# Flamingo-style gated cross-attention block with a quantised FFN: DVE and SyncE do the output path's steps in another order, the integer weights are made in thirds, and DVE normalises two groups

## The diff under test

- SyncE, in a step: the x load of batch i+3 and the context load go ahead of the four DMAs of `keys_low_spread`, the x load also ahead of `reciprocals_spread`, and the eight DMAs of `keys_high_spread` go to the end of the step.
- DVE, in a step: the reciprocals of batch i-2 are taken at the end of step i, instead of at the start of step i+1 after the statistics that wait for x; `values_biased` goes from after the fourth row maximum to ahead of the residual sum; `residual_statistics` from after the fifth maximum to after the first; `top_kept` goes to a place ahead of the wait for the output product.
- The integers of w1 are made in steps 3, 4 and 5, one piece in each, and those of w2 in steps 60, 61 and 62 instead of all in step 64; w2 is loaded in step 6.
- In the second stage DVE normalises groups 0 and 1, with eight operations of 128x256, and GpSimd passes the semaphores on; GpSimd starts with group 2.

```
@@ SyncE step
                 if exists(i, -3):
                     reciprocals_saved(i - 3, other)
                     odd_heads_moved(other, halved(r, turn, -3))
-                if exists(i, -3):
-                    reciprocals_spread(i - 3, other, halved(r, turn, -3))
-                if exists(i, 0):
-                    keys_low_spread(i, halved(r, turn, 0), r // 2, par, par)
-                if exists(i, 1) and r % 2 == 1:
-                    keys_high_spread(halved(r, turn, 1), ((r + 1) // 2) % 2)
                 if exists(i, -1) and exists(i, 3):
                     sp.wait_ge(xres_ready, i)
                     load_x(i + 3, slot(r, 3))
+                if exists(i, -3):
+                    reciprocals_spread(i - 3, other, halved(r, turn, -3))
                 if r % 2 == 0 and exists(i, 4):
                     sp.wait_ge(ct_lo, halved(r, turn, 2) + 1)
                     load_ctx(i + 4)
+                if exists(i, 0):
+                    keys_low_spread(i, halved(r, turn, 0), r // 2, par, par)
                 if exists(i, -2):
                     denominators(i - 2, par)
                 if exists(i, -4):
                     store(i - 4, r)
+                if exists(i, 1) and r % 2 == 1:
+                    keys_high_spread(halved(r, turn, 1), ((r + 1) // 2) % 2)
...
-                if isinstance(i, int) and i == BATCH - RING:
+                if isinstance(i, int) and i == 6:
                     sp.wait_ge(w_int, 1)
                     sp.dma_start(w2_raw, w2.rearrange("(c p) f -> p c f", p=P)).then_inc(w2_loaded, 16)
@@ GpSimd, second stage
             def step_b(g, slot, turn):
                 r = slot % 2
-                if later(g, 1):
+                if not later(g, 2):
+                    group_scalars(g + 1, slot + 1)
+                    return
+                if later(g, 2):
                     pool.wait_ge(x2b_loaded[r], 16 * turn + 16)
...
-            pool.wait_ge(var2_ready, 1)
-            pool.wait_ge(x2b_loaded[0], 16)
-            centre(0, mean2[:, 0:GT])
             pool.wait_ge(scale2_ready, 1)
             group_scalars(0, 0)
+            for g in range(2):
+                pool.wait_ge(first_scaled, g + 1)
+                pool.sem_inc(lnv_ready, 1)
+                pool.sem_inc(centred, 1)
@@ DVE
-            def integer_weights(raw, scale, recip, ints, shape):
...
+            def integer_weights(piece, raw, scale, recip, ints, shape):
+
+                if piece == 0:
+                    link(dve.tensor_reduce(scale[:], raw, AX.X, ALU.max, apply_absolute_value=True))
+                    link(dve.tensor_scalar(scale[:], scale[:], Q_EPS, 1.0 / 127.0, ALU.max, ALU.mult))
+                    link(dve.reciprocal(recip[:], scale[:]))
+                elif piece == 1:
+                    link(dve.tensor_tensor(raw, raw, recip[:].unsqueeze(2).to_broadcast(shape), ALU.mult))
+                else:
+                    round_int(ints[:], raw).then_inc(w_int, 1)
...
                 if exists(i, 2):
                     statistics(i + 2, slot(r, 2), turned(r, turn, 2), par)
                     dve.wait_ge(ln1_bn_t, QT * i + 3 * QT)
-                if exists(i, -3):
-                    reciprocal_sums(i - 3, 1 - par, halved(r, turn, -3))
+                if exists(i, -5):
+                    top_kept(i - 5, slot(r, -1))
                 if exists(i, 2):
                     aggregate(i + 2, par)
                 if exists(i, -4):
                     dve.wait_ge(xres_ready, i - 3)
                     dve.wait_ge(op_done, i - 3)
-                if exists(i, -5):
-                    top_kept(i - 5, slot(r, -1))
+                if exists(i, 1):
+                    values_biased(i + 1, slot(r, 1))
                 if exists(i, -4):
                     residual(i - 4, r)
...
-                if isinstance(i, int) and i == 3:
+                if isinstance(i, int) and 3 <= i < 6:
                     dve.wait_ge(w1_loaded, 16)
-                    integer_weights(w1_raw, s_w1, r_w1, w1_int, [P, FC, D])
-                if isinstance(i, int) and i == BATCH:
+                    integer_weights(i - 3, w1_raw, s_w1, r_w1, w1_int, [P, FC, D])
+                if isinstance(i, int) and BATCH - RING <= i < BATCH - 1:
                     dve.wait_ge(w2_loaded, 16)
-                    integer_weights(w2_raw, s_w2, r_w2, w2_int, [P, CH, FF])
+                    integer_weights(i - BATCH + RING, w2_raw, s_w2, r_w2, w2_int, [P, CH, FF])
                 for u in range(UNITS):
                     if exists(i, 0):
                         maxima(i, par, u)
+                    if u == 0 and exists(i, -4):
+                        residual_statistics(i - 4, r)
                     if u in (1, 2) and exists(i, 1):
                         queries_low(i + 1, slot(r, 1), u - 1)
-                    if u == 3 and exists(i, 1):
-                        values_biased(i + 1, slot(r, 1))
                     if u == 3 and exists(i, 2):
                         inputs_low(i + 2)
-                    if u == 4 and exists(i, -4):
-                        residual_statistics(i - 4, r)
+                if exists(i, -2):
+                    reciprocal_sums(i - 2, par, halved(r, turn, -2))
...
+            dve.wait_ge(scale2_ready, 1)
             for r in range(RING):
                 dve.wait_ge(x2_stored[r], 16 * (1 + BATCH // RING))
+
+            for g in range(2):
+                dve.wait_ge(x2b_loaded[g], 16)
+                for t in range(GT):
+                    at = g * GT + t
+                    last = dve.tensor_scalar(u_t[:, g, t], x2_t[:, g, t], mean2[:, at:at + 1], scale2[:, at:at + 1],
+                                             ALU.subtract, ALU.mult)
+                last.then_inc(first_scaled, 1)
```

More of the change, by code:

```diff
@@ L196, in build @@
         whi, wlo, sel_ready, w_int, wT_done, wT_ready = (sem(n) for n in ("whi", "wlo", "sel_ready", "w_int", "wT_done", "wT_ready"))
-        dve_chain = sem("dve_chain")
+        dve_chain, first_scaled = sem("dve_chain"), sem("first_scaled")
         ln1_bn_t, ln1_mv_t, ln1_ve_s, ln1_rstd, xn_ready, mean_negated, shift_ready, xn_second = (
```

## What the kernel has to compute

```
def _L0_xattn_ref(Q, K, V, Wq, bq, Wk, bk, Wv, bv, Wo, bo):
    q = _split_heads(Q @ Wq + bq)
    k = _split_heads(K @ Wk + bk)
    v = _split_heads(V @ Wv + bv)
    scores = jnp.einsum('bhqd,bhkd->bhqk', q, k) * scale
    P = jax.nn.softmax(scores, axis=-1)
    O = jnp.einsum('bhqk,bhkd->bhqd', P, v)
    ...
    return O @ Wo + bo

def _L0_ffn_ref(x, w1, b1, w2, b2):
    ...
    def quant_act_uint8(x):
        s = jax.lax.stop_gradient(jnp.maximum(jnp.max(x), EPS)) / 255.0
        q = jnp.clip(jnp.round(x / s), 0.0, 255.0) * s
        return (_ste(x, q), s)
    def quant_weight_int8_perchannel(w):
        s = jax.lax.stop_gradient(jnp.maximum(jnp.max(jnp.abs(w), axis=1, keepdims=True), EPS)) / 127.0
        q = jnp.clip(jnp.round(w / s), -128.0, 127.0) * s
        return (_ste(w, q), s[:, 0])
    ...
    h = jax.nn.relu(quant_linear(x, w1, b1))
    return quant_linear(h, w2, b2)

x = x + jnp.tanh(g_xattn[0]) * _L0_xattn_ref(_layernorm(x, axis=-1), ctx_1024, ctx_1024, ...)
x = x + jnp.tanh(g_ffn[0]) * _L0_ffn_ref(_layernorm(x, axis=-1), w1, b1, w2, b2)
```

## The kernel as it stood

| | |
|---|---|
| time, median of 3 | 1436.81 us (1432.56 to 1441.68) |
| the profiled execution | 1434.97 us, span 1433.2 us |
| busy share of the span | PE 88%, PEld 66%, DVE 76%, ACT 73%, POOL 46% |
| end of the first stage's last residual sum | 1012.8 us |
| first maximum of the second stage | 1038.3 us |

### Profiler output for the unedited kernel

How to read it: one execution, slowest core, us unless ns; L and a number is a source line. 1 busy time by engine, 2 the same in 40 slices (tenths; PEclk the granted TensorE clock), 3 DMA queues, 4 the chain that set the end, 5 groups by cost and what they waited for, 6 DMA issues and landing times.

```text
span 1433.2 us, 31437 instructions
## 1 busy us (share of the span) xinstructions
PE 1264.0 (88%) x9640; PEld 947.9 (66%) x9640; DVE 1086.3 (76%) x2203; ACT 1050.8 (73%) x1742; POOL 655.7 (46%) x724
## 2 busy tenths in 40 slices
PE   3889989999999998999989999897298888999998
PEld 2667777777777777777777777775244444666665
DVE  2777767777787776777767777685299998888887
ACT  4678777788777877778777788775366664777785
POOL 6234444444444444444444444433498861333332
PEclk9899999999999999999999999998599999999999
DMA  3222333323333233332333323332243320445444
GB/s 105 72 74 88 97 104 93 104 85 96 104 93 105 86 99 100 93 105 85 96 100 93 109 85 97 104 112 76 80 134 114 102 88 14 154 141 162 144 149 147
DMA packets 155145, 146.60 MB, mean 102 GB/s; under 512 B 41952, under 2 KB 142560, under 8 KB 155104
## 3 DMA queue, kind: packets, MB, share of 16 engines
q1 hardware_dynamic: 155104, 146.08, 33.4%
HBM read 78.39 MB, written 34.60 MB: 79 GB/s over the span
## 4 chain that ended last, share of the span: by engine, by line
PE 32%; issue 23%; DVE 15%; POOL 12%; DMA 7%; SPq 6%; ACT 3%; DVEq 1%; POOLq 0%; ACTq 0%
PE psum L907 11%; PE psum L936 7%; DVE acc_max L1134 5%; SPq L313 4%; DVE m_neg L1023 3%; PE psum L722 2%; PE psum L843 2%; POOL o_f L469 2%; DVE q_pair L995 2%; POOL o_lo L473 2%; DMA x_dram<-xres 2%; DMA x_t<-in_x 2%; PE psum L828 2%; PE psum L724 2%; PE psum L723 2%
## 5 line engine op out<-in xcount | busy, mean ns | idle before, releaser
L1023 DVE TENSOR_REDUCE m_neg<-psum 128x4 f32<-128x480 f32 x512 | 326.0, 651 | 60.3 <-PE psum L801 52.1
L595 ACT ACTIVATE probs<-psum 120x512 f32<-120x512 f32 x512 | 294.4, 591 | 96.8 <-PE psum L829 86.3
L828 PE MATMUL psum<-q_pair,kh_hi 128*120 128x256 f32 x1024 | 284.6, 299 | 2.3 <-ACT probs L595 1.1
L907 PE MATMUL psum<-xqT,w1q 128*128 (+1 forms) x1024 | 255.0, 383 | 22.2 <-DVE acc_max L1134 16.8
L829 PE MATMUL psum<-q_max,kh_lo 80*120 80x256 f32 x1024 | 270.9, 286 | 0.0
L801 PE MATMUL psum<-kh_hi,q_pair 128*128 128x480 f32 x512 | 209.6, 410 | 24.6 <-DVE m_neg L1023 20.0
L828 PEld LDWEIGHTS psum<-q_pair,kh_hi 128*120 128x120 f32 x1024 | 190.8, 186 | 43.8 <-issue 26.1
L710 ACT ACTIVATE h_i<-psum,hid_bias,hid_scale 128x512 int16<-128x512 f32 x256 | 178.2, 778 | 55.4 <-PE psum L907 45.6
L469 POOL TENSOR_TENSOR o_f<-od,r_rows 128x512 f32<-128x512 f32 x64 | 82.1, 1283 | 262.2 <-DMA r_rows<-r_dram 189.1
L829 PEld LDWEIGHTS psum<-q_max,kh_lo 80*120 80x120 f32 x1024 | 190.2, 186 | 9.7
L907 PEld LDWEIGHTS psum<-xqT,w1q 128*128 128x128 bf16 x1024 | 92.0, 98 | 130.4 <-DVE acc_max L1134 29.0
(11 more groups left out here) (149 smaller groups left out, 2693.0 us busy)
## 6 DMA issues: line engine op xcount, KB each, us to landing
x_t<-x_dram SPq DMA_DIRECT2D x64, 512.0 KB, 4.1
x_t<-in_x SPq DMA_DIRECT2D x64, 256.0 KB, 2.7
r_rows<-r_dram SPq DMA_DIRECT2D x128, 128.0 KB
x_dram<-xres SPq DMA_DIRECT2D x64, 256.0 KB, 2.2
out<-y_t SPq DMA_DIRECT2D x32, 512.0 KB, 3.2
kh_hi<-k_hi_n SPq DMA_DIRECT2D x256, 60.0 KB, 2.2
od<-od SPq DMA_DIRECT2D x64, 128.0 KB, 2.0
ctx_t<-in_ctx SPq DMA_DIRECT2D x32, 240.0 KB, 3.1
```

Source lines behind the costliest of these rows:

```text
L595: act.activation(probs[0:KEYS, c, hl:hl + 2], bank[B_ST[p % 2]][0:KEYS].rearrange("k (e s) -> k e s", e=2), ACT.Exp, scale=SCALE).then_inc ...
L828: pe.matmul(dst, kh_hi[:, r // 2, h, j, r % 2, c], q_pair[:, r, c, h], start=True, stop=False)
L907: last = pe.matmul(bank[banks + i], w1q[:, c, f * P:(f + 1) * P], xqT[:, c, bass.ds(g * GROUP, GROUP)], start=(c == 0), stop=(c == CH - 1))
L1023: dve.tensor_reduce(m_neg[:, par, t, h:h + 4], bank[B_S[u % 2]][:, 0:HH * KEYS].rearrange("p (h k) -> p h k", h=HH), AX.X, ALU.max, negate ...
```

## Timing with the edit

Run time went up by 0.87%.

| | before | after |
|---|---|---|
| time, median | 1436.12 us (4 runs, 1432.56 to 1441.68) | 1448.93 us (4 runs, 1447.37 to 1450.34) |
| ratio | | 1.0087, 95% interval 1.0057 to 1.0116 |
| span of the profiled execution | 1433.2 us | 1447.5 us |

The change made the kernel 0.9% slower. The forecast was 1433 us, within 1% and slightly faster. The time lies in the forecast range, but the difference went the other way. The kernel before took 1441.8, 1440.6 and 1442.4 us when it was timed again beside the experiments, and not 1436.1; so a difference of medians from different timings is uncertain by some 6 us, while each ratio compares with the kernel before of the same timing.

A forecast was written before the change was run, and what follows sets the result against it. The prediction took the pipeline over the batches, about 1010 us with TensorE nearly dense, as most of the time. Its sum was 1436.8 - 1 (pairs) - 1 (w1) + 3 (w2) - 4.5 (second stage) = 1433 us, range 1410 to 1456.

The forecast's parts named there:

- the rest of the delay fits into the wait for o_lo: Steady steps on TensorE: what the values product's saved 0.3 us leaves of the sixth score product's delay vanishes in waiting for o_lo.
- the steady pairs of steps: Pipeline over the batches: between -0.5 and +0.5 us per pair, -16 to +16 us over 32 pairs, likeliest -1.
- the sixth product's delay: Sixth score product, waiting for DVE's fourth maximum behind added statistics and values: comes 0.4 to 0.8 us later.
- the strongest way to a slower kernel: Sixth score product's delay isn't absorbed, costing 0.9 us in each of 64 steps: about 1465 us; no chance of its own.
- earlier reciprocals don't reach TensorE, 0.4 us a pair at best: GpSimd's 157.7 us wait shrinks, but TensorE's 1.66 us wait stays, less 0.4 us at best where ScalarE no longer awaits o_f.
- thirds of w2: Integers of w2 on DVE move from the drain, where they hid, into dense steps: +3 us.
- The start of the second stage: Scaling of group 0 misses two GpSimd operations of 1.9 us, gains 1.2 us of DVE work: -4 to -5 us.
- The values product: TensorE, behind the sixth score product: no longer waits about 0.3 us for values_biased.
- the thirds of w1: Integers of w1 in thirds of about 2.3 us each: change little, -1 us.

## Review

### Why the prediction was wrong

**The main cause.** The whole change takes 1448.9 us against 1436.1 because the change puts the residual's statistics behind the first row maximum. With that one operation put back behind the fifth, and all else as changed, the kernel took 1424.2 us, 1.15% less than the kernel before in the same timing. So this placement costs 24.8 us by the medians and turns a gain into a loss. In the other direction, the statistics and the biased values moved in the kernel before, and nothing else, made it 1.5% slower (1460.8 us; before, in the same timing, 1441.8). Each step holds eight score products whose banks DVE must free. The sixth waits for the fourth maximum, and what DVE does ahead of that maximum can delay it. TensorE's wait for the maxima rose from 11.6 to 37.6 us between 130 and 900 us, and went down to 6.9 us with the statistics put back.

**The step that failed: "the rest of the delay fits into the wait for o_lo".** The prediction put the steady pairs of steps at -1 us in all, since the sixth product's delay would be absorbed; in the trace 26 pairs took 9.5 us more. The delay was forecast as 0.4 to 0.8 us; measured from the fifth product to the sixth it is 0.7 us in one step of the pair and 0.3 in the other. It then let the wait for `o_lo` absorb it. That wait fell only from 1.66 to 1.37 us in the steps compared, and a pair of steps went from 29.6 to 30.2 us (from one output's residual to that two batches later, 409.90 to 439.51 and 411.71 to 441.91 us). Two things stand against absorption. First, the long wait for `o_lo` comes in one step of a pair only (25 times between 130 and 900 us), and the other step had nothing to absorb with: from its first score product to that of the next step it went from 14.84 to 15.15 us, the step with the wait from 14.78 to 15.06. Second, the wait isn't fixed in time: `ctxT_hi`, on which the chain to `o_lo` hangs, comes behind ScalarE's last exponentials, and in the step compared these now waited 0.90 us for the delayed score products, where they had followed `o_hi` without a wait; so what the earlier `o_f` gave ScalarE (`o_hi` no longer waits 0.75 us for it) went into waiting for TensorE. ScalarE's wait for the softmax's score products rose from 66.5 to 107.0 us between 130 and 900 us. When TensorE slips, that chain slips with it. The prediction named this as the strongest way to a slower kernel and left it out of its sum. Its price for it doesn't come out either: 0.9 us in each of 64 steps is 58 us, which would give 1494 us, and the 1465 us given are 0.9 us in each of 32 pairs. Measured were 0.6 us in the pair compared and 0.37 us on average.

**The second step that failed: earlier reciprocals don't reach TensorE, 0.4 us a pair at best.** They were taken for work off the path, as GpSimd is held by the context's remainder. But a late `o_f`, which waits for the spread reciprocals, holds ScalarE's queue at `o_hi`, and behind that stand two exponentials, a copy and `ctxT_hi`. With the reciprocals back in their old place (and the statistics behind the fifth maximum) the kernel took 1454.0 us, 29.9 us more than the 1424.2 us with the early ones. TensorE's wait for `o_lo` was then 49.6 instead of 32.6 us, ScalarE's for `o_f` 40.8 instead of 22.8 us, and the granted clock fell to half 13 times for 3.4 us between the residuals of batches 3 and 55, against never. At half clock 3.4 us lose at most 1.7 us of TensorE's work, so the 13 falls account for at most 22 us; how the loss divides between waits and clock is not settled. This gain was measured with SyncE's new order alone, not with the old one. Without DVE's new order, SyncE's went with a loss: with all of DVE's old order, and the thirds and the new start of the second stage kept, the kernel took 1458.7 us, above the 1441.8 us of before, and the thirds of w2 account for only some 5 us of that. Which of SyncE's moves costs it is not shown. The x load ahead of the spread explains little: in a long step of that kernel the spread was issued 1.87 us behind the write of the reciprocals (418.06 to 419.93 us) instead of 1.77 (408.84 to 410.61 us).

**The clock hid part of the loss.** Between the residuals of batches 3 and 55 the clock of the kernel before fell to half four times (3.4 us each), the first time after this wait of 1.84 us, and the changed kernel's never.

```profile
243.56 0.39 PE L722 MATMUL psum<-w_hi,o_hi 128*128 128x256 f32 x1 [1.84 <-POOL o_lo L473]
```

So the 9.5 us that those 26 pairs lost are net of up to 6.8 us won back by the clock.

**The thirds of w2: +3 us forecast, 5.1 measured.** The mechanism was right: in step 64 they were hidden, and in dense steps they hold up the maxima. With w2 made in step 64 the kernel took 1443.9 instead of 1448.9 us, and the stretch from batch 55 to 63 took 5.9 us less in the trace. The size was wrong. The pieces stand whole ahead of the first maximum, with 2.7, 2.3 and 1.2 us (the forecast took about 2.3 us each). The residuals of batches 57 to 59 fell back by 3.4, 2.4 and 2.3 us against before, so the last piece cost more than it lasts; why is not shown.

**The start of the second stage: -4.5 us forecast, -1.9 measured in the trace.** DVE's normalising brought the first maximum 9 us nearer to the last residual (25.5 to 16.5 us). But the 6.8 us behind GpSimd's reduction, which the prediction quoted without a cause, is a delay of the next `tensor_tensor`, whichever that is. It passed from group 0 to group 2, and DVE stood idle there for 6.6 us. With a `tensor_tensor` of 128x1 placed right behind the reduction and the semaphores passed on by DVE, the kernel took 1444.8 us, 4.1 us less. The Trainium skill, GPSIMD Engine Reference, section 2.1 Instruction dispatch, says that the first call of a freshly loaded kernel pays about 6 us of instruction loading that no instruction in the profile shows. The trace agrees in size, with 6.8 us before and 7.2 us ahead of the 0.18 us operation; that code is loaded there no run shows directly.

**What held.** The values product follows the sixth score product after 0.41 us instead of 0.55, as it no longer waits for its bias; the forecast had 0.3 us for this. The stretch up to the residual of batch 3 took 1.0 us less, as forecast for the thirds of w1, but two kernels that are the same up to there took 1.3 and 1.9 us more than this, so the gain is not clear of the noise.

### What to carry to other kernels

When an in-order engine frees the banks for another, count what stands ahead of each release that TensorE waits for; 0.66 us of side work in the wrong gap cost 25 us over 64 batches here, and four maxima later it was no longer on the path. Before letting a wait absorb a delay, ask whether it is there in every step, and follow it back: if its releaser hangs on the delayed engine, it moves along and absorbs little. And ask of each operation on ScalarE or GpSimd that waits for a DMA what stands in the queue behind it, since that is what is late.

### What the runs showed of the hardware

The first `tensor_tensor` on GpSimd behind a reduction over the partitions starts 6.8 to 7.2 us late, however small it is (0.18 us), while `tensor_copy` of 128x4 runs 0.8 us behind it. Behind the second such reduction of the kernel before, the next `tensor_tensor` starts after 6.9 us (1198.22 to 1205.15 us), though another wait may share in that. In the kernel with the late reciprocals, TensorE's granted clock fell from full to 0.51 in the stretch after it had waited 2.45 us, and the longer waits for `o_lo` (49.6 against 32.6 us) went with 13 such falls against none; so a wait on this path can cost more than its length.
